# Loads, rounding and order of the opening stage of an attention and feed-forward layer on eight cores

**Profile.** The page is one execution under the profiler, slowest core; times in us unless marked ns, Lnnn a source line. Parts: engine busy times, 40 slices in busy tenths (PEclk is TensorE's granted clock), DMA queues, the critical chain, the costliest instruction groups (busy, mean ns, idle before and its releaser), DMA issues.

```text
span 1670.3 us, 24633 instructions; the slowest of 8 cores (1666.5 to 1670.3 us)
## 1 busy us (share of the span) xinstructions
PE 1629.6 (98%) x7816; PEld 749.3 (45%) x7816; DVE 1073.4 (64%) x1542; ACT 612.0 (37%) x1009; POOL 124.0 (7%) x238
## 2 busy tenths in 40 slices
PE   3999999999999999999999999999999999999997
PEld 1554444444444444444444444444444444444443
DVE  3876555546764676577567657656855765686656
ACT  1643777755542222221222222122212212222256
POOL 0000100000010101010110101010100101010100
PEclk9999999999999999999999999999999999999999
DMA  8752762123486445544543655355364536537576
GB/s 219 244 97 43 118 105 39 26 51 105 148 184 119 78 75 95 104 87 70 101 87 66 104 98 94 59 101 98 56 112 89 102 51 107 96 60 115 104 210 244
DMA packets 42604, 173.76 MB, mean 104 GB/s; under 512 B 4848, under 2 KB 4976, under 8 KB 37488
## 3 DMA queue, kind: packets, MB, share of 16 engines
q0 software_dynamic: 33408, 121.65, 42.4%
q1 hardware_dynamic: 9072, 50.53, 9.2%
HBM read 277.02 MB, written 16.78 MB: 176 GB/s over the span
## 4 chain that ended last, share of the span: by engine, by line
PE 95%; DVE 2%; DMA 2%; ACT 1%; issue 1%; DVEq 0%; POOL 0%; ACTq 0%; SPq 0%; POOLq 0%
PE ps L781 44%; PE ps L787 20%; PE ps L709 6%; PE ps L696 5%; PE ps L549 4%; PE ps L534 3%; PE ps L908 3%; PE ps L751 2%; PE ps L642 2%; PE ps L671 2%; DMA xt<-x_tiles 1%; PE ps L526 1%; DMA wvb<-wv_pe 1%; PE ps L682 0%; PE ps L720 0%
## 5 line engine op out<-in xcount | busy, mean ns | idle before, releaser
L781 PE MATMUL ps<-h,wrow 128*128 128x512 f16 x976 | 220.6, 379 | 0.0
L781 PE MATMUL ps<-f,wpair 128*128 128x512 f16 x976 | 220.6, 379 | 0.0
L781 PE MATMUL ps<-h,wpair 128*128 128x512 f16 x976 | 220.6, 379 | 0.0
L1630 ACT COPY ps<-ps 128x512 f32<-128x512 f32 x117 | 66.9, 572 | 286.1 <-PE ps L787 223.3
L1195 DVE TENSOR_TENSOR wrow<-wpair 128x2048 bf16<-128x2048 bf16 x61 | 74.7, 1225 | 136.9 <-PE ps L781 136.9
L781 PEld LDWEIGHTS ps<-h,wpair 128*128 128x128 bf16 x976 | 95.5, 98 | 115.2
L781 PEld LDWEIGHTS ps<-h,wrow 128*128 128x128 bf16 x976 | 95.5, 98 | 115.2
L781 PEld LDWEIGHTS ps<-f,wpair 128*128 128x128 bf16 x976 | 95.5, 98 | 115.2
L1326 DVE TENSOR_TENSOR out_tm<-out_tm,ps 128x512 f32<-128x512 f32 x192 | 126.9, 686 | 19.6 <-PE ps L787 18.4
L506 POOL DMA_DIRECT2D wpair<-wgu_pe x128 | 68.6, 545 | 840.4 <-PE ps L787 339.9
L1663 ACT ACTIVATE ps<-ps 128x512 f32<-128x512 f32 x61 | 35.6, 583 | 230.1 <-DVE ps L1277 230.1
(11 more groups left out here) (189 smaller groups left out, 2180.8 us busy)
## 6 DMA issues: line engine op xcount, KB each, us to landing
wpair<-wgu_pe POOLq DMA_DIRECT2D x128, 512.0 KB, 8.9
wpair<-wd_pe POOLq DMA_DIRECT2D x62, 512.0 KB, 7.7
xt<-x_tiles SPq DMA_DIRECT2D x15, 1024.0 KB, 7.0
wqp<-wq_pe POOLq DMA_DIRECT2D x16, 512.0 KB, 6.6
wob<-wo_t POOLq DMA_DIRECT2D x16, 512.0 KB, 12.8
xo<-x_tiles SPq DMA_DIRECT2D x8, 1024.0 KB, 6.9
x2s<-row SPq DMA_DIRECT2D x8, 1024.0 KB, 9.1
x2r<-x2s SPq DMA_DIRECT2D x8, 1024.0 KB, 16.2
```

Source lines behind the costliest of these rows:

```text
L781: mm = t.matmul(bk, weights[:, c * 128:(c + 1) * 128], moving(c), start=(first and c == 0), stop=(c == 7), skip_group_check=True)
L1630: a.copy(b4, b3).then_inc(a_c, 1)
```

**Timings so far.**

- time, three runs: 1696.87 us median (1670.95 to 1741.22)
- profiled execution, its time: 1671.8 us
- span of its slowest core (7): 1670.3 us
- TensorE busy / VectorE / ScalarE / GpSimd: 98% / 64% / 37% / 7%
- TensorE's share of the chain that ended last: 95%
- inverse deviation of one tile, ScalarE, Ln and Exp: 0.30 and 0.20 us
- statistics of one tile, VectorE: 4 x 0.681 us, then 0.26 us
- h1t of tile 0 written: 11.28 to 12.63 us
- TensorE busy from 0 to 50 us: 22.3 us

**Task.**

```python
def _layernorm(x, axis=-1, eps=1e-5):
    m = jnp.mean(x, axis=axis, keepdims=True)
    v = jnp.var(x, axis=axis, keepdims=True)
    return (x - m) / jnp.sqrt(v + eps)

# attention, x is (4, 2048, 2048)
q = (x @ Wq.T)...  # 16 heads
k = (x @ Wk.T)...  # 4 heads
v = (x @ Wv.T).reshape(b, t, N_KV, HS).transpose(0, 2, 1, 3)
att = softmax(mask(q k^T * scale)); y = att v; return y @ Wo.T
# feed-forward
gate, up = jnp.split(jnp.einsum('bsh,oh->bso', h, w_gate_up), 2, axis=-1)
out = jnp.einsum('bsi,hi->bsh', silu(gate) * up, w_down)

x = x + _layernorm(_L0_attn_ref(_layernorm(x), Wq, Wk, Wv, Wo))
x = x + _layernorm(_L0_ffn_ref(_layernorm(x), w_gate_up, w_down))
```

**Patch.** Wv is loaded as fp32 by SyncE's queue into four staging buffers, in between the tiles of x, which for tiles 1 to 4 come in halves; ScalarE rounds parts 0 to 2 to bf16 after the copies of tiles 1 to 3, GpSimd rounds part 3. The values of the first four tiles are computed in quarters (one per part of Wv) in an order of their own, and products on a constant (`fill`) stand before and among them: 48, 12, 6 and 16. From tile 4 on the loop of before remains, with VectorE's `h1_rows` of a tile placed in the middle of the next tile's statistics, and each tile's inverse deviation ahead of the copies of the tile before.

```diff
@@ -115,17 +115,23 @@
 KS["t", 7] = _k + 1
 
 
-K1 = []
-for _n0 in range(16):
+EARLY = 4
+K1 = [("t", n, y) for n in range(EARLY) for y in range(2)] + [("v", n, 0) for n in range(EARLY)]
+for _n0 in range(EARLY, 16):
     K1 += [("t", _n0, 0), ("t", _n0, 1)]
-    if _n0 <= 1:
-        K1.append(("v", _n0, 0))
-    elif _n0 >= 3:
+    if _n0 > EARLY:
         K1.append(("v", _n0 - 1, 0))
 K1.append(("v", 15, 0))
 I1 = {e: i for i, e in enumerate(K1)}
 
 
+
+OPENING = [("t", 0), ("w", 12), ("t", 1), ("v", 0, 0), ("v", 1, 0), ("w", 6),
+           ("t", 2), ("v", 0, 1), ("v", 1, 1), ("v", 2, 0), ("v", 2, 1),
+           ("t", 3), ("v", 0, 2), ("v", 1, 2), ("v", 2, 2), ("v", 3, 0), ("v", 3, 1), ("v", 3, 2),
+           ("v", 0, 3), ("v", 1, 3), ("v", 2, 3), ("v", 3, 3), ("w", 16)]
+
+
 HX = [("k", 0, 0), ("k", 1, 0), ("q", 0, 0), ("q", 1, 0), ("k", 0, 1), ("k", 1, 1)]
 NHX = len(HX)
 OWN = 4
@@ -136,7 +142,6 @@
     return sum(1 for e in HX[:n] if e[0] == "k")
 
 
-SERIAL = 2
 NXT = 5
 NK1 = len(K1)
 
@@ -237,6 +242,7 @@
     xt = ([A(f"xt{i}", [128, 2048], F32, R2 + 8192 * i) for i in range(3)]
           + [A(f"xt{3 + i}", [128, 2048], F32, R6 + 9216 * i) for i in range(2)])
     h1t = [A(f"h1t{i}", [128, 2048], F16, R2 + 24576 + 4096 * i) for i in range(2)]
+    wvs = [A(f"wvs{i}", [128, 2048], F32, R0 + 8192 * i) for i in range(4)]
     wvb = A("wvb", [128, 8192], BF16, R3)
     wkb = A("wkb", [128, 8192], BF16, R3 + 16384)
     kf = A("kf", [128, 10240], BF16, R4)
@@ -356,6 +362,7 @@
     d_wv = [S(f"d_wv{i}") for i in range(4)]
     d_wk = [S(f"d_wk{i}") for i in range(4)]
     d_x0 = [S(f"d_x0{i}") for i in range(4)]
+    d_xh = [[S(f"d_x{n}h{j}") for j in range(2)] for n in range(1, EARLY + 1)]
     d_xt = [S(f"d_xt{i}") for i in range(NXT)]
     d_wq = [S(f"d_wq{i}") for i in range(4)]
     d_w = [S(f"d_w{i}") for i in range(NRING)]
@@ -365,7 +372,7 @@
     d_f = [S("d_f0"), S("d_f1")]
     a_pre = S("a_pre")
     v_mix = S("v_mix")
-    g_const = S("g_const")
+    g_const, g_wv, a_wv = S("g_const"), S("g_wv"), S("a_wv")
     v_bn6, v_bn2, v_nm, v_h1t = S("v_bn6"), S("v_bn2"), S("v_nm"), S("v_h1t")
     v_m, v_sum, v_y = S("v_m"), S("v_sum"), S("v_y")
     v_x2, v_h2t, v_a, v_st, v_fin = S("v_x2"), S("v_h2t"), S("v_a"), S("v_st"), S("v_fin")
@@ -416,13 +423,29 @@
             q.dma_start(out=xt[0].ap()[:, 512 * j:512 * (j + 1)],
                         in_=x_in[0, :, 512 * j:512 * (j + 1)]).then_inc(d_x0[j], 16)
         q.dma_start(out=ident.ap(), in_=id16[:, :]).then_inc(d_id, 16)
-        for n in range(1, 16):
-            if n <= 3:
-                q.wait_ge(d_wv[n], 16)
+
+
+        def load_halves(n):
+            for j in range(2):
+                q.dma_start(out=xt[n].ap()[:, 1024 * j:1024 * (j + 1)],
+                            in_=x_in[n, :, 1024 * j:1024 * (j + 1)]).then_inc(d_xh[n - 1][j], 16)
+
+        def load_wv(c):
+            q.dma_start(out=wvs[c].ap(), in_=wv[c, :, :]).then_inc(d_wv[c], 16)
+
+        load_halves(1)
+        load_wv(0)
+        load_halves(2)
+        load_wv(1)
+        load_halves(3)
+        load_wv(2)
+        load_wv(3)
+        load_halves(EARLY)
+        for n in range(EARLY + 1, 16):
             if n >= NXT:
                 q.wait_ge(v_h1t, n - NXT + 1)
             q.dma_start(out=xt[n % NXT].ap(), in_=x_in[n, :, :]).then_inc(d_xt[n % NXT], 16)
-            if n == 3:
+            if n == NXT:
                 q.dma_start(out=msk.ap(), in_=mk[:, :]).then_inc(d_msk, 16)
         q.wait_ge(p_c, 24)
         for s in range(8):
@@ -449,14 +472,10 @@
 
 
     def gpsimd_program(g):
-        def load_wv(c):
-            g.dma_start(out=wvb.ap()[:, 2048 * c:2048 * (c + 1)], in_=wv[c, :, :]).then_inc(d_wv[c], 16)
-
+        g.memset(ones.ap(), 1.0).then_inc(g_const, 1)
         g.memset(eps_sb.ap(), EPS).then_inc(g_const, 1)
-        g.memset(ones.ap(), 1.0).then_inc(g_const, 1)
-        g.wait_ge(d_x0[0], 16)
-        for c in range(4):
-            load_wv(c)
+        g.wait_ge(d_wv[3], 16)
+        g.tensor_copy(wvb.ap()[:, 6144:8192], wvs[3].ap()).then_inc(g_wv, 1)
         for m in range(4):
             g.wait_ge(p_k1, I1["t", 9 + m, 1] + 1)
             g.dma_start(out=wkb.ap()[:, 2048 * m:2048 * (m + 1)], in_=wk[m, :, :]).then_inc(d_wk[m], 16)
@@ -513,28 +532,61 @@
 
 
     def tensor_program(t):
+
+
+        def fill(n):
+            for _ in range(n):
+                t.matmul(bank(7), ones.ap(), _ap(ones, 0, [[128, 128], [0, 4], [1, 128]]),
+                         start=True, stop=True, skip_group_check=True)
+
+        def bank_free(e):
+            if I1[e] >= 8:
+                t.wait_ge(a_k1, I1[e] - 7)
+
+        def turn(x):
+            t.wait_ge(v_h1t, x + 1)
+            for y in range(2):
+                bank_free(("t", x, y))
+                i = I1["t", x, y]
+                to = ps_hf[:, 1024 * (i % 8):1024 * (i % 8 + 1)]
+                for c in range(8):
+                    mm = t.transpose(to[:, c * 128:(c + 1) * 128],
+                                     h1t[x % 2].ap()[:, (y * 8 + c) * 128:(y * 8 + c + 1) * 128], ident.ap())
+                mm.then_inc(p_k1, 1)
+
+        def value_part(x, part):
+            src, at = (h1own, x) if x < 8 else (h1oth, x - 8)
+            if part == 0:
+                bank_free(("v", x, 0))
+            t.wait_ge(a_k1, I1["t", x, part // 2] + 1)
+            if x < EARLY:
+                if part == 3:
+                    t.wait_ge(g_wv, 1)
+                else:
+                    t.wait_ge(a_wv, part + 1)
+            for c in range(4 * part, 4 * part + 4):
+                mm = t.matmul(bank(I1["v", x, 0] % 8), src.ap()[:, c * 1024 + at * 128:c * 1024 + (at + 1) * 128],
+                              wvb.ap()[:, c * 512:(c + 1) * 512],
+                              start=(c == 0), stop=(c == 15), skip_group_check=True)
+            if part == 3:
+                mm.then_inc(p_k1, 1)
+
+        t.wait_ge(g_const, 1)
+        fill(48)
         t.wait_ge(d_id, 16)
-        for i, (kind, x, y) in enumerate(K1):
-            bk = bank(i % 8)
-            bk_hf = ps_hf[:, 1024 * (i % 8):1024 * (i % 8 + 1)]
-            if i >= 8:
-                t.wait_ge(a_k1, i - 7)
-            if kind == "t":
-                if y == 0:
-                    t.wait_ge(v_h1t, x + 1)
-                for c in range(8):
-                    mm = t.transpose(bk_hf[:, c * 128:(c + 1) * 128],
-                                     h1t[x % 2].ap()[:, (y * 8 + c) * 128:(y * 8 + c + 1) * 128], ident.ap())
+        for e in OPENING:
+            if e[0] == "w":
+                fill(e[1])
+            elif e[0] == "t":
+                turn(e[1])
             else:
-                t.wait_ge(a_k1, I1["t", x, 1] + 1)
-                src, at = (h1own, x) if x < 8 else (h1oth, x - 8)
-                for c in range(16):
-                    if x == 0 and c % 4 == 0:
-                        t.wait_ge(d_wv[c // 4], 16)
-                    mm = t.matmul(bk, src.ap()[:, c * 1024 + at * 128:c * 1024 + (at + 1) * 128],
-                                  wvb.ap()[:, c * 512:(c + 1) * 512],
-                                  start=(c == 0), stop=(c == 15), skip_group_check=True)
-            mm.then_inc(p_k1, 1)
+                value_part(e[1], e[2])
+        for kind, x, y in K1[3 * EARLY:]:
+            if kind == "v":
+                for part in range(4):
+                    value_part(x, part)
+            elif y == 0:
+                turn(x)
 
         def h_raw(x, k_half, ts, c):
             src = h1oth if HX[x][2] else h1own
@@ -928,18 +980,21 @@
         v.bn_aggr(ST[k % 2][1].ap(), rows6).then_inc(v_bn2, 1)
 
     def vector_program(v):
-        def x_stats(n):
+        def x_stats(n, first, end):
             b6 = ST[n % 2][0]
-            if n >= 2:
-                v.wait_ge(v_h1t, n - 1)
-            for j in range(4):
+            for j in range(first, end):
                 if n == 0:
                     v.wait_ge(d_x0[j], 16)
-                elif j == 0:
-                    v.wait_ge(d_xt[n % NXT], 16 * (n // NXT + (n % NXT != 0)))
+                elif n <= EARLY and j % 2 == 0:
+                    v.wait_ge(d_xh[n - 1][j // 2], 16)
+                elif n > EARLY and j == 0:
+                    v.wait_ge(d_xt[n % NXT], 16 * (n // NXT))
+                if n >= 2 and j == 0:
+                    v.wait_ge(v_h1t, n - 1)
                 bn = v.bn_stats(b6.ap()[:, 6 * j:6 * j + 6], xt[n % NXT].ap()[:, 512 * j:512 * (j + 1)])
-            bn.then_inc(v_bn6, 1)
-            aggregate(v, n, b6.ap())
+            if end == 4:
+                bn.then_inc(v_bn6, 1)
+                aggregate(v, n, b6.ap())
 
         def h1_rows(n):
             _, b2, rs, _ = ST[n % 2]
@@ -949,12 +1004,14 @@
             v.tensor_scalar(h1t[n % 2].ap(), xt[n % NXT].ap(), b2.ap()[:, 0:1], rs.ap(),
                             ALU.subtract, ALU.mult).then_inc(v_h1t, 1)
 
-        for n in range(16):
-            x_stats(n)
```

(28 more changed lines are left out.)

**Forecast.** The opening was bound by when TensorE's steady pace begins and the products then left: tile 4's transposes near 51 us as before, 3.45 us less to do, gaining 3 to 4 of 1,671: 1,667 us, range 1,659 to 1,676.

**Outcome.** Run time stayed within half a per cent, up by 0.21%.

The kernel after the change is slower by 0.21%: the ratio of its times to those of before is 1.0021, with a 95% interval of 1.0012 to 1.003. Its median over all 16 executions is 1,674.81 us; that of before, measured beside it, is 1,671.26.

What follows compares the result with a forecast made beforehand.

Steps and rivals of the forecast that it cites:

- the pace behind the gaps: Value products after ScalarE's rounding waits in early tiles: full pace, 0.216 us each, 8.6 us for the last 40.
- way to slower: TensorE at half pace after 3.5 us waits: last 40 products and 16 fillers cost 12 us more, kernel 1,679 us.
- the likeliest case: Opening with TensorE at full pace after the waits: gain 3 to 4 us, kernel 1,667 us.
- the gain without it: End of the opening: tile 4's transposes start near 51 us as before, 3.45 us less to do, gain 3 to 4.
- The cycle of a tile: Early tiles: ordered passage through ScalarE, from inverse deviation to rounding and handovers, 7 us per tile.
- The terms of ScalarE and VectorE: Per early tile: inverse deviation 0.6 us, h1 1.35, two copies 2.0, rounding of a Wv part 2.0.
- The opening filler: First 48 products: start near 1.5 us, pace doubles after about 7 us, end near 15, after tile 0 is normalised (12.6).
- the loads of Wv as fp32: Opening loads: x and Wv, nine MB, land every 3.1 us per MB, so Wv's parts lie ready before use.
- the steady pace from tile 4 on: Later tiles of the opening: DVE's pace of 4.3 us a tile stays.
- the stages behind it: Kernel after the opening: later stages stay as before.

**Why the prediction was wrong.**

**The main cause.** The prediction was 1,667 us, 4 under before; the kernel took 1674.6, 3.9 more than before (1670.7). TensorE waits 3.5 us in each of three early tiles, while ScalarE copies the transposes and then rounds a part of Wv, and on four of the eight cores its granted clock falls to 0.50 behind all three, on the other four behind two of them. On the slowest core the 8, 16 and 40 value products behind the waits took 3.27, 5.30 and 10.48 us. With 15 filler products put into each of the three waits, and nothing else altered, the groups took 1.89, 3.61 and 8.79 us, which is 4.8 us less (an average core had lost 4.0), the next stage (the keys) began 4.3 us earlier on an average core, and the kernel took 1670.4 us in place of 1674.6, which is no slower than before. The Trainium skill, "TensorE: Matmul & The Clock Gate", section "HAM oscillation — how this bites in real kernels", tells of a kernel that falls back to the slow clock behind the wait ahead of each burst of products; the trace of the slowest core agrees, with 0.50 granted behind each of its three waits; on four other cores one wait of the same 3.5 us was passed at full pace.

**The step that failed first: the pace behind the gaps.** The prediction saw the three waits (it had them at 3.5 us each, as measured) and priced the products behind them at 0.216 us. It kept half pace as its way to slower, with all 40 products and the filler of 16 slow, 12 us, and 1,679 us. In the run only a part of each group was slow: 1.7 us lost in the 40, 4.8 in all three groups, and the filler of 16 ran at full pace. (With the 0.40 us a product that it cites, its 56 products cost 10 to 11 us more, not 12.) So the mechanism was named, at over twice its size, and left out of the likeliest case, where it was put at nothing.

**The step that failed second: the gain without it.** The prediction had tile 4's transposes start near 51 us "as before", with 3.45 us less left to do, and so a gain of 3 to 4 us. But 50.9 us was the slowest core of the profile of before: its eight cores start these transposes from 47.2 us on and begin the keys between 102.8 and 106.5 us, at 104.3 on average. With the gaps filled the keys begin at 103.1: 1.2 us earlier on an average core, not 3.5. And even that is one execution of each. Over 24 executions the cores of before span 1667.5 us on average (1668.3 in the profiled one), over 9 those of the kernel with filled gaps 1667.8 (1667.2 in its profiled one). So with full pace kept the kernel takes 1670.4 us and not 1,667, and no gain is shown.

**The cycle of a tile.** Predicted was 7 us from one tile's transposes to the next. On the slowest core of the change it was 9.0 (18.4 to 27.4 us) and 9.7 (27.4 to 37.1), since the values of the earlier tiles, at half pace, stand ahead of the next transposes in TensorE's queue: tile 2 was normalised at 25.1 us and its transposes began at 27.4. With the gaps filled the cycle was 7.6 and 8.0. That tile 4's transposes then start near 51 us, as predicted (50.5 and 51.1 on two cores), is in part luck. On core 7 the copies of tile 0 ended at 16.2 us, not 17, and the three cycles up to the last rounding took 22.1 us, not 21. The terms of ScalarE and VectorE were right: 1.91 us measured for a rounding, against an estimate of 2.0, and 1.35 us for h1t.

**The opening filler.** That the 48 products would end near 15 us and tile 0 wait for them was close: they end at 13.9 us. The prediction supposed half pace for 7 us of them; about the first nine ran so, 3.9 us. But the filler buys nothing: without any filler the kernel takes 1674.1 us, and without the 6 and 16 products 1674.2.

**What held.** In the changed kernel the loads of Wv as fp32 between the tiles of x were never what the values waited for; the steady pace from tile 4 on (4.35 us a tile) and the stages behind it stayed, up to the final stores, which took 0.9 us longer on average. The waits come from where the rounding sits: with all four parts rounded by GpSimd, and loads and order as in the change, the kernel takes 1667.5 us, 0.9982 of before (0.9971 to 0.9993).

**What to carry to other kernels.**

When a change puts waits of a few us into TensorE's stream, allow for half pace behind each of them, and look at the granted clock there, on more than one core: here a wait of 3.5 us cost 1.3 to 1.7 us in the products behind it, or nothing. Filler belongs into the wait itself; filler ahead of it was worth nothing here. Put a conversion on an engine that is not between two steps of the chain: moving three roundings of 1.9 us off ScalarE was worth 7.1 us. And read the end of a stage on all cores before subtracting from one: here the cores of one execution began the keys up to 3.7 us apart, as much as the whole forecast gain.

**What the runs showed of the hardware.**

- The granted-clock column does not show every slow stretch. In the first 43 us of before it reads 1.00 while 16 products take 6.48 us, against 3.45 at full pace; without filler it reads 1.00 from 10 to 15 us while 16 transposes take 1.87 us against 1.06. The durations have to be read beside it. A stretch of before, then one without filler (length, busy us of TensorE, instructions, granted clock, share of the DMA engines, GB/s):

```profile
38.00:40.00 2.00, 2.00 (x6) 1.00 1.06 332
...
10.00:15.00 5.00, 1.87 (x16) 1.00 1.03 270
```

- VectorE and GpSimd got in each other's way. Where GpSimd's rounding of a 128x2048 part began 0.03 us before VectorE's normalisation, the latter took 2.95 us in place of 1.35, and ended 1.1 us after the rounding did; where VectorE had begun first, on another core, the rounding took 2.50 us in place of 1.89. The Trainium skill, "SBUF — State Buffer", section "Who interferes with whom", states that a pair of ports is shared by the two and held by one of them as an exclusive lock; these durations agree, VectorE's 2.95 being a little under the rounding's 1.89 and its own 1.35 together.
